# Second attention of a two-layer cross-attention kernel: row tiles served two at a time instead of one at a time

### What is the reference?

```python
x = x + L0_xattn(layernorm(x), ctx); x = x + L0_ffn(layernorm(x))
x = x + L1_xattn(layernorm(x), ctx); x = x + L1_ffn(layernorm(x))
# in L1_xattn
q_r = einsum('bshq,hqr->bhsr', q_big, W_qr)
k_r = einsum('bld,hdr->bhlr', kv_rope, W_kr)
scores = einsum('bhsr,bhlr->bhsl', q_r, k_r)
attn = softmax(scores, axis=-1)
ctx_c = einsum('bhsl,bld->bhsd', attn, kv_rope)
```

### Which lines change?

On TensorE, ScalarE, VectorE and GpSimd alike, the steps that fall due after an even tick are held back until the odd tick's S step has been issued, then both ticks' steps follow. Within such a bundle PT and KV come first and PV last. From tick 25 on (`after` is 26) nothing is held. Numbers of instructions, buffers, banks and waits stay as they are.

```diff
-            out = []
+            out, held = [], []
             for i, tick in enumerate(ticks):
                 out.append(tick)
-                out += [step for at, _, step in due if at == i]
+                held += [step for at, _, step in due if at == i]
+                if i + 1 < after and i % 2 == 0:
+                    continue
+                if i < after:
+                    held.sort(key=lambda step: step[0] == "PV")
+                out += held
+                held = []
             return out + [step for at, _, step in due if at >= len(ticks)]
```

### What did one profiled run look like?

The page is one execution under the profiler, slowest core; times in us unless marked ns, Lnnn a source line. Parts: engine busy times, 40 slices in busy tenths (PEclk is TensorE's granted clock), DMA queues, the critical chain, the costliest instruction groups (busy, mean ns, idle before and its releaser), DMA issues.

```text
span 794.2 us, 12017 instructions
## 1 busy us (share of the span) xinstructions
PE 681.5 (86%) x4229; PEld 546.6 (69%) x4235; DVE 511.8 (64%) x1041; ACT 416.1 (52%) x779; POOL 251.1 (32%) x278
## 2 busy tenths in 40 slices
PE   0799999762899999998798999999999799799975
PEld 0587777552777777778696878988888377566542
DVE  4886677476466665633867777457776545777676
ACT  2614566454456556522327778458786532455453
POOL 2000652133132232107305748218374001122233
PEclk9988899865899999999589999999999999999999
DMA  8563951499557656679410132322368982111000
GB/s 261 197 232 112 328 151 57 132 395 339 194 185 244 177 169 185 173 243 270 128 31 1 52 93 62 73 52 52 90 180 214 352 286 74 54 53 41 14 14 30
DMA packets 82973, 119.00 MB, mean 150 GB/s; under 512 B 40770, under 2 KB 63038, under 8 KB 79330
## 3 DMA queue, kind: packets, MB, share of 16 engines
q1 hardware_dynamic: 79777, 109.71, 43.1%
q0 software_dynamic: 3136, 8.53, 4.5%
HBM read 97.15 MB, written 27.62 MB: 157 GB/s over the span
## 4 chain that ended last, share of the span: by engine, by line
PE 56%; issue 15%; DVE 12%; ACT 7%; POOL 4%; DMA 3%; ACTq 1%; SPq 0%; DVEq 0%; POOLq 0%
PE PS L148 11%; PE PS L150 10%; PE PS L149 10%; PE PS L1314 4%; PE PS L1491 3%; PE PS L1676 3%; PE PS L1375 3%; POOL wraw L910 3%; PE PS L1416 2%; ACT w_hi L963 2%; DMA raw<-wkv_in 2%; PE PS L1405 2%; PE PS L1467 1%; PE PS L1699 1%; PE PS L1358 1%
## 5 line engine op out<-in xcount | busy, mean ns | idle before, releaser
L910 POOL TENSOR_TENSOR wraw<-wraw,rinv 128x361 f32<-128x361 f32 (+1 forms) x104 | 80.4, 785 | 105.5 <-DVE rinv L1895 104.8
L1738 DVE TENSOR_TENSOR w_lo<-w,w_hi 128x1408 fp32r<-128x1408 f32 x40 | 64.8, 1620 | 38.4 <-ACT w_hi L963 38.4
L1052 ACT ACTIVATE wraw<-PS,nmx 128x361 f32<-128x361 f32 (+1 forms) x104 | 58.5, 564 | 23.6 <-DVE nmx L1902 20.9
L1902 DVE TENSOR_REDUCE nmx<-PS 128x1 f32<-128x361 f32 (+1 forms) x104 | 54.5, 527 | 22.6 <-PE PS L150 22.2
L861 POOL DMA_INDIRECT xb<-xn_scratch,rows x20 | 36.4, 1820 | 102.6 <-PE PS L1286 99.5
L938 POOL TENSOR_TENSOR wraw<-gs,us 128x352 f32<-128x352 f32 (+1 forms) x28 | 26.7, 955 | 131.9 <-ACT gs L1229 103.5
L1905 DVE TENSOR_TENSOR pt_lo<-PS,pt_hi 128x384 fp32r<-128x384 f32 (+1 forms) x104 | 55.3, 531 | 14.3 <-ACT pt_hi L1058 13.4
L963 ACT CAST w_hi<-w 128x1408 fp32r x40 | 54.7, 1369 | 18.1 <-issue 9.6
L148 PE MATMUL PS<-w_hi,xt_hi 128*128 128x352 f32 x160 | 57.3, 358 | 6.1 <-DVE xt_lo L1732 6.0
L1491 PE MATMUL PS<-ident,wraw 128*128 128x128 f32 x312 | 51.9, 275 | 4.7 <-POOL wraw L910 2.8
L1314 PE MATMUL PS<-w,ht 128*128 128x512 f32 (+1 forms) x120 | 54.9, 593 | 0.7 <-DVE ht L1750 0.7
(11 more groups left out here) (275 smaller groups left out, 1867.4 us busy)
## 6 DMA issues: line engine op xcount, KB each, us to landing
w<-w_in SPq DMA_DIRECT2D x20, 768.0 KB, 5.7
w<-w_in SPq DMA_DIRECT2D x8, 1408.0 KB, 12.1
fq_raw<-foldq_in SPq DMA_DIRECT2D x6, 1088.0 KB, 7.7
cx_raw<-tile_scratch SPq DMA_DIRECT2D x6, 1024.0 KB, 5.0
ys_scratch<-yb SPq DMA_DIRECT2D x20, 256.0 KB
ctx_scratch<-ctxo SPq DMA_DIRECT2D x24, 192.0 KB, 1.9
fp_raw<-foldp_in SPq DMA_DIRECT2D x6, 640.0 KB, 5.8
wraw<-wup_in SPq DMA_DIRECT2D x12, 256.0 KB, 4.0
```

The lines of the kernel that those rows point to most:

```text
L910: pool.tensor_tensor(P1[slot][0:rows, 0:NK], P1[slot][0:rows, 0:NK], rinv[0:rows, jj, t:t + 1].broadcast_to((rows, NK)), ALU.mult).then_in ...
L1052: act.activation(P1[weights_slot(m, t)][r, 0:NK], PS[r, scores_bank(m, t), 0:NK], ACT.Exp, bias=nmx[r, jj, t:t + 1], accum_out=rsum[r, jj, ...
L1738: dve.tensor_tensor(WL[which][:, :], w12_of(dve_wlo.e, which), WH[which][:, :].bitcast(F32), ALU.subtract) \
L1902: dve.tensor_reduce(nmx[r, jj, t:t + 1], PS[r, scores_bank(m, t), 0:NK], AX.X, ALU.max, negate=True).then_inc(C["max"], 1)
```

### What were the times without the change?

| what | value |
|---|---|
| measured time, median of three | 794.08 us (793.75 to 795.1) |
| span of the profiled execution | 794.2 us |
| TensorE busy in the span | 681.5 us (86%) |
| VectorE, ScalarE, GpSimd busy | 511.8, 416.1, 251.1 us |
| the second attention's row tiles, first to last score | 423.0 to 607.1 us |
| start of two neighbouring score steps | 484.39 and 485.75 us |
| 482 to 489 us: PE, DVE, ACT, POOL busy of 7 us | 6.45, 4.88, 5.07, 5.00 us |
| 503 to 510 us (PR steps): the same | 7.00, 2.33, 2.32, 0.78 us |
| TensorE idle ahead of first matmuls of products ("issue") | 4.5 us in 12 waits, longest 0.4 |
| ahead of these on `pt_lo` by name | 3.3 us in 4 waits |
| TensorE ahead of a transpose on GpSimd's scaling | 2.8 us in 8 waits |

### Faster or slower?

The kernel now needs 2.7% more time.

The kernel became slower: 816.78 us median of six runs (815.28 to 818.95) beside 794.48 us for the kernel before on the same chip, a ratio of 1.0266 with a 95% interval of 1.0237 to 1.0296. The profiled execution has a span of 815.3 us.

What follows compares the result with a forecast made beforehand. TensorE was taken to set the pace between 423 and 607 us. 1 to 2 us more for each of four pairs of batches, part absorbed in the query steps, made +3.5 us: 797.5 us, range 790 to 805.

Steps and rivals of the forecast that it cites:

- TensorE sets the pace, and its own new order saves under 1 us: Between 423 and 607 us TensorE is the limit; transposes issued in pairs save 0.01 us a pair, under 1 us in all.
- A tighter ring: VectorE and ScalarE in half the turned tiles' bundles: dependent steps take 2.65 to 2.75 us for two tiles, removing their slack.
- 1 to 2 us for each pair of batches: Attention stage: time added to each of the four pairs of batches, before part is absorbed in the query steps.
- The first product waits longer, for its low part: TensorE, first product of a group: its 0.37 us wait grows in about half the groups, the low part behind two maxima.
- The keys' steps add about 1 us a batch: The keys' steps lie in the chain of VectorE and ScalarE work and add about 1 us each batch.
- Part of it is absorbed in the query steps: Query steps, where TensorE alone is busy, take up part of the added 1 to 2 us per pair of batches.
- the whole +3.5 us: Whole kernel: net time added by the change after part is absorbed in the query steps.
- The way to the other side: TensorE saves 0.08 us of switching 50 times and 4.5 us of waits, ending at 788 us; faster by over 0.2%: 0.27.

### Why the prediction had the right sign and a sixth of the size

The main cause: on ScalarE, the new order puts both tiles' exponentials (0.56 us each) ahead of all copies of the bundle, the copies that empty the product's only PSUM bank, turn over the keys' bank and deliver the turned tiles. TensorE, which sets the pace of this stage, stands still for them. Its idle time in the stage rose from 14.6 to 31.6 us, and its busy time by 6.0 us, about what four stretches of 3.4 us at half clock cost. Together that is the 23.0 us by which the stage grew. With ScalarE alone put back to the old order and all other engines in the new one, the kernel took 798.84 us, a ratio of 1.0027 (0.9998 to 1.0055) to the kernel before, where the whole change had 1.0266; the stage took 200.1 us instead of 220.1, with the clock at 1.00. Of the 12.6 us of idle time that went with it, 7.6 lie ahead of the first products of groups (14.0 us became 6.4). VectorE alone put back was not run, so what its order adds while ScalarE is grouped is not shown.

Point by point:

- **TensorE sets the pace, and its own new order saves under 1 us.** Right: no saving shows in the time. Two turns in a row were priced at 0.57 us from a turn and a keys' turn in the trace of before. After, six transposes start at 456.89 and the next matmul at 457.46: 0.57 us. With TensorE alone in the new order the kernel took 797.58 us, a ratio of 1.0027 (0.9996 to 1.0059); its busy time in the stage was 1.2 us less and its idle time 3.7 us more than before.
- **A tighter ring: two maxima and two exponentials stand before the turned tile's copy and low part.** Right as to ScalarE, wrong as to what it costs. The prediction closed the ring over VectorE and ScalarE, found its length about equal to TensorE's, and charged 1 to 2 us for each pair of batches. The loss is not in the steady bundles but at a few steps where TensorE needs in the same bundle what ScalarE delivers last. With two such steps moved, the turn that shares the keys' bank one bundle later and the first product behind the next score steps, the kernel went from 1.0266 to 1.0061, and the ring was the same but for one turned tile.
- **The first product waits longer, for its low part.** The wait grew, for another reason. Eight first products waited 1.70 or 1.43 us. In the example at 439.96 us the low part had been complete for 1.1 us; what ended 0.1 us ahead of the product was ScalarE's copy out of the single product bank. Before, the last product of one group and the first of the next stood a tick apart, and the copy lay between them: 0.37 us of waiting. The change put them into one bundle. When ScalarE made that copy ahead of the turned tiles' copies, the waits fell to 0.94 and, in three of four, 0.62 us, though the kernel as a whole took 823.13 us, as other copies then came later. The prediction took the name of the tile in the wait for its cause and never asked what frees the bank.
- **The keys' steps add about 1 us a batch.** Near in size, but a step was overlooked: in odd batches the keys' turn and the turn of row tile 5, which uses the same bank, fell into one bundle. That is 2.10 us of standing still, three times. The keys' own turn waits 4.2 us in four where it waited nothing, and here the prediction's reason holds: the low part that it needs (479.19 to 479.73 us) stands behind two maxima, and the turn starts at 479.88. Before, the turn of tile 5 waited 2.0 us in all, so the keys' steps cost 6.3 + 4.2 - 2.0 = 8.5 us more over seven batches, 1.2 us a batch. With tile 5's turn one bundle later the kernel took 811.13 us (1.0196).
- **Part of it is absorbed in the query steps.** Nothing of the kind is seen: the idle time and the busy time that were added make up the whole 23.0 us.
- **Nothing was said of the clock.** The stage had a granted clock of 1.00 and was taken to keep it. After, four stretches ran at 0.54, each right behind a wait: of 2.10 us at 453 and 572 us, of 1.26 us at 480 and 599 us. The Trainium skill, "TensorE: Matmul & The Clock Gate", section "What's actually happening", says that the two rates are 1.2 and 2.4 GHz and that activity is what lifts the lower one; by that rule, waits can cost a second time as slower matmuls, and the trace agrees (0.32 us between starts behind the wait, 0.17 at full clock). Not every wait brings it: the third wait of 2.10 us, which ends at 505 us, and the 1.70 us waits kept the clock. Why these and not those is left open.
- **The sums.** At about 1 us a batch, the keys' steps alone come to 7 us or so over the seven batches that turn keys, more than the whole +3.5 us, and the count of 1 to 2 us for a pair has no other term written out. The way to the other side doesn't add up either: 50 times 0.08 us and 4.5 us of waits, taken from 794.08, give 785.6 us and not 788.

The step that failed is the total: 1 to 2 us for a pair of batches, charged to a ring between VectorE and ScalarE, and +3.5 us in all. In its place the profiles show 23.0 us in the stage. Of these, 17.0 us are idle time of TensorE: 8.5 at the keys' steps, 6.2 ahead of the first products of groups (14.0 beside 7.8), the rest small; most of it lies in waits on two banks that the prediction did not follow. The other 6.0 us are the clock, a term that it did not have. The measured time is 22.3 us above the kernel before. The direction was right, in part by luck: that ScalarE would deliver its copies later was foreseen, but the ring that carried the +3.5 us is not where the loss was found.

### What carries over to other kernels?

When steps are grouped, walk each engine's list and ask for every wait whether its producer now stands in the same group, and behind what; a buffer's release (the copy that empties a single bank) is such a producer as much as its data is. Order need not be the same on all engines: here grouping on TensorE alone costs nothing that can be measured, while grouping the engine that empties its banks as well costs about 2.4%, or 19 us. An engine that is only about 70% busy (ScalarE here: 140.6 of 197.1 us) can still be the wrong one to delay, as its short copies are what the busy engine waits for.

### What did the runs show of the hardware?

- ScalarE does not pull a ready copy ahead. In the kernel after, the product was complete at 438.26 us and its copy started at 439.35, behind two exponentials and two copies. The Trainium skill, "PSUM — Partial Sum Buffer", section "Engine vs sequencer instructions", calls the queues of ScalarE, VectorE and GpSimd strictly first in, first out; the trace agrees for this copy.
- A wait's named releaser can be a bystander. The 1.70 us wait is put down to VectorE's low part, which ended at 439.69; the copy ended at 439.86, and moving that copy moved the wait (0.94 us, 0.1 us behind the copy's end).
- Turning two tiles back to back is no cheaper than turning them apart: 0.57 us for six transposes, and two single turns take 0.25 us each. The matmul behind either starts its successor 0.08 to 0.09 us late, which makes 0.65 or 0.66 us both ways.
